# A four-layer decoder kernel: one program chooses the experts of four streams' eight tiles, behind the streams' rounds

## The edit

Stream programs of d1 and d2 end with the turned, normalized tiles. A new program, `pair_ends`, takes its turns behind the round's steps: `pick_experts` makes the logits of all eight tiles into one PSUM bank and chooses for all of them in one chain of VectorE operations, `route` counts and places, VectorE computes the shares (`expert_shares`) after the rows, and `expert_bias` adds the experts' bias to the eight tiles in two halves of four. In d2 the stream adds the cross attention's output into the tile kept for the whole kernel (`x_all`). A round has 36 steps in d1 (37 before) and 8 in d2 (12 before), and the first round's scatter issues 2 rows a step (4 before in d2, 1 in d1 both times), starting `PICK_STEPS + 2` steps behind the round (2 before).

```diff
-ROUND_STEPS = {"d1": 37, "d2": 12}
+ROUND_STEPS = {"d1": 36, "d2": 8}
+PICK_STEPS = {"m1": 1, "m2": 2}
...
+        g_flat = g4[:, :, :].rearrange("p j e -> p (j e)")
+        PT = STREAMS * T2
+        W_PICK = Work(PT, xg=None, xn=None, xnT=None, ctxT=None, qT=None, kT=None, soft=None, probsT=None, v_tm=None,
+                      t_a=g_flat.rearrange("p (a n) -> p a n", a=2), bigD=None, oraw=None, vbd0=None, stats=None, mv=None, rstd=None,
+                      veps=None, mlw=None, small=mlw[:, 5:10, :], peak=None)
+        W_PICK.logits, W_PICK.turned = g_flat[:, 0:64], g_flat[:, 64:128]
+        W_PICK.gT = t_b[0:E2, 0:2, :]
...
-                token_rows(D_, g, (t, "router"), W.xnT, C["router"], E1)
...
-                token_rows(D_, g, (t, "cent"), W.xnT, C["cent"], E2)
-                yield
-                b = D_.claim(pe, g, (t, "gT"), "act")
-                pe.wait_ge(READY.sem, READY.at(g, 1))
-                for j in range(T2):
-                    ins = tr(b[0:E2, P * j:P * j + P], W.g4c[:, j, 0:E2])
-                D_.fill(g, (t, "gT"), ins)
-                yield
-                b = D_.claim(pe, g, (t, "bias"), "dve")
-                D_.wait_read(pe, g, (t, "gT"))
+
+            def pick_experts(name, g):
+
+                t, E = ("l1m" if name == "m1" else "l2m"), EXPERTS[name]
+                b = D_.claim(pe, g, ((t, STREAMS), "logits"), "dve")
+                for s in range(STREAMS):
+                    D_.wait_read(pe, g, ((t, s), "xnT"))
+                    for j in range(T2):
+                        k = T2 * s + j
+                        ins = mm(b[:, E * k:E * k + E], tile(HALF[s].xnT, j), C["router" if name == "m1" else "cent"])
+                D_.fill(g, ((t, STREAMS), "logits"), ins)
+                yield from pause(PICK_STEPS[name])
+
+            def expert_bias(g):
+                t = ("l2m", STREAMS)
+                SHARES = sig("m2_shares", 1)
+                pe.wait_ge(SHARES.sem, SHARES.at(g, 0))
+                for i in range(2):
+                    b = D_.claim(pe, g, (t, "gT", i), "act")
+                    for j in range(TPG):
+                        ins = tr(b[0:E2, P * j:P * j + P], gates2[:, PT * g + TPG * i + j, :])
+                    D_.fill(g, (t, "gT", i), ins)
+                yield
                 wait_load(pe, "b2b3", 0, 2)
-                for j in range(T2):
-                    ins = mm(b[:, P * j:P * j + P], W.gT[:, P * j:P * j + P], b2sb[:, :])
-                D_.fill(g, (t, "bias"), ins)
+                for i in range(2):
+                    b = D_.claim(pe, g, (t, "bias", i), "dve")
+                    D_.wait_read(pe, g, (t, "gT", i))
+                    for j in range(TPG):
+                        ins = mm(b[:, P * j:P * j + P], W_PICK.gT[:, i, P * j:P * j + P], b2sb[:, :])
+                    D_.fill(g, (t, "bias", i), ins)
...
-                pe.wait_ge(made.sem, own.stop // T2)
+                pe.wait_ge(made.sem, part + 1)
...
+            def pair_ends(name, g):
+                yield from pick_experts(name, g)
+                yield from route(name, g)
+                if name == "m2":
+                    yield from expert_bias(g)
+
             def four_streams(program, d, name):
                 take_turns(*(behind(rounds(program, d, s), LAG * (s // HALVES)) for s in range(STREAMS)),
-                           behind(route(name, 0), LAG + ROUND_STEPS[d]))
-                take_turns(route(name, 1))
+                           behind(pair_ends(name, 0), LAG + ROUND_STEPS[d]))
+                take_turns(pair_ends(name, 1))
...
-                SH = stage("d2", "shift", s)
-                act.wait_ge(SH.sem, SH.at(g, 1))
-                run(own, W.g4b[:, :, 0:E2], W.g4[:, :, 0:E2], ACT.Exp, stage("d2", "exp", s))
-                yield
-                evac(D_, own, g, (t, "gT"), W.gT, N2, rows=slice(0, E2))
+
+            def pick_experts(own, name, g):
+                if name == "m2":
+                    D_.wait_read(act, g, (("l2m", STREAMS), "logits"))
+                    run(own, W_PICK.turned, W_PICK.logits, ACT.Exp, sig("m2_exp", 1))
+                yield from pause(PICK_STEPS[name])
+
+            def expert_bias(own, g):
+                for i in range(2):
+                    evac(D_, own, g, (("l2m", STREAMS), "gT", i), W_PICK.gT[:, i, :], rows=slice(0, E2))
...
-                b = D_.take(dve, g, (t, "router"))
-                lg = W.g4[:, :, 0:E1]
-                D_.done(own, g, (t, "router"), V.tensor_copy(lg, heads(b[:, 0:T2 * E1], T2)))
-                own.sync()
-                first_max(own, W, lg, E1, hot1[:, tiles, :], sig("m1_hot", 0))
...
-                add_out(own, g, (("l2x", s), "out"), W.xg)
-                norm_stats(own, g, W.xg, ph, W)
-                yield
-
-                t = ("l2m", s)
-                norm_scale(own, g, W.xg, xn_keep[:, tiles, :], ph, 2, XN, W)
-                yield
-                b = D_.take(dve, g, (t, "cent"))
-                D_.done(own, g, (t, "cent"), V.tensor_scalar(W.g4[:, :, 0:E2], heads(b[:, 0:T2 * E2], T2), -1.0, 88.0, ALU.mult, ALU.min))
-                own.sync()
-
-                own.did(V.memset(W.small[:, 6, 0:1], 0.0), stage("d2", "shift", s))
-                EC = stage("d2", "exp", s)
-                dve.wait_ge(EC.sem, EC.at(g, 1))
-                gt, g2 = W.g4[:, :, 0:E2], W.g4b[:, :, 0:E2]
+                b = D_.take(dve, g, (("l2x", s), "out"))
+                D_.done(own, g, (("l2x", s), "out"), V.tensor_tensor(x_all[:, tiles, :], W.xg, heads(b[:, 0:N2], T2), ALU.add))
+                own.sync()
+                norm_stats(own, g, x_all[:, tiles, :], ph, W)
+                yield
+
+                norm_scale(own, g, x_all[:, tiles, :], xn_keep[:, tiles, :], ph, 2, XN, W)
+                yield
+
+            def pick_experts(own, name, g):
+                tiles, E = pair_tiles(g), EXPERTS[name]
+                key = (("l1m" if name == "m1" else "l2m"), STREAMS), "logits"
+                gt, g2 = by_tile(W_PICK.logits, E), by_tile(W_PICK.turned, E)
+                b = by_tile(D_.take(dve, g, key), E)
+                if name == "m1":
+                    D_.done(own, g, key, V.tensor_copy(gt, b))
+                    own.sync()
+                    first_max(own, W_PICK, gt, E1, hot1[:, tiles, :], sig("m1_hot", 0))
+                    yield
+                    return
+                D_.done(own, g, key, V.tensor_scalar(gt, b, -1.0, 88.0, ALU.mult, ALU.min))
+                yield
+                EC = sig("m2_exp", 1)
+                dve.wait_ge(EC.sem, EC.at(g, 0))
                 own.did(V.tensor_scalar(g2, g2, 1.0, None, ALU.add))
                 own.sync()
                 own.did(V.reciprocal(gt, g2))
                 own.sync()
                 one1 = hot2[0][:, tiles, :]
-                first_max(own, W, gt, E2, one1)
+                first_max(own, W_PICK, gt, E2, one1)
                 own.sync()
                 own.did(V.scalar_tensor_tensor(g2, one1, -2.0, gt, ALU.mult, ALU.add))
                 own.sync()
                 one2 = hot2[1][:, tiles, :]
-                first_max(own, W, g2, E2, one2)
+                first_max(own, W_PICK, g2, E2, one2)
                 own.sync()
                 both = both2[:, tiles, :]
                 own.did(V.tensor_tensor(both, one2, one1, ALU.add), sig("m2_hot", 0))
-                own.sync()
-                share, total = W.g4c[:, :, 0:E2], W.small[:, 2, 0:T2]
+                yield
+
+            def expert_shares(own, g):
+                tiles, gt = pair_tiles(g), by_tile(W_PICK.logits, E2)
+                both, share = both2[:, tiles, :], gates2[:, tiles, :]
+                total, part_of = W_PICK.small[:, 2, 0:PT], W_PICK.small[:, 3, 0:PT]
                 own.did(V.tensor_tensor(share, both, gt, ALU.mult))
                 own.sync()
                 own.did(V.tensor_reduce(total, share, AX, ALU.add))
                 own.sync()
-                own.did(V.reciprocal(W.small[:, 3, 0:T2], total))
-                own.sync()
-                own.did(V.tensor_tensor(share, share, bc(W.small[:, 3, 0:T2].unsqueeze(2), [P, T2, E2]), ALU.mult), stage("d2", "ready", s))
-                own.sync()
-                own.did(V.tensor_copy(gates2[:, tiles, :], share))
-                yield
-                yield
-                b = D_.take(dve, g, (t, "bias"))
-                settle(dve)
-                D_.done(own, g, (t, "bias"), V.tensor_tensor(x_all[:, tiles, :], W.xg, heads(b[:, 0:N2], T2), ALU.add))
-                own.sync()
+                own.did(V.reciprocal(part_of, total))
+                own.sync()
+                own.did(V.tensor_tensor(share, share, bc(part_of.unsqueeze(2), [P, PT, E2]), ALU.mult), sig("m2_shares", 1))
+                own.sync()
+
+            def expert_bias(own, g):
+                yield
+                for i in range(2):
+                    b = D_.take(dve, g, (("l2m", STREAMS), "bias", i))
```

(70 more changed lines are left out.)

## What the kernel has to compute

```python
# layer 1, feed-forward
logits = h @ router_w
expert_idx = jnp.argmax(logits, axis=-1)
for e in range(E):
    ...
    out = out + jnp.where((expert_idx == e)[..., None], y, 0.0)
...
# layer 2, feed-forward
gates = jax.nn.sigmoid(u @ centroids.T)
topk_vals, topk_idx = jax.lax.top_k(gates, TOP_K)
mask = jnp.zeros_like(gates).at[jnp.arange(n)[:, None], topk_idx].set(topk_vals)
gates = mask / jnp.sum(mask, axis=-1, keepdims=True)
h = jax.nn.gelu(jnp.einsum('nd,edf->enf', u, W1) + b1[:, None, :], approximate=False)
outs = jnp.einsum('enf,efd->end', h, W2) + b2[:, None, :]
out = jnp.einsum('ne,end->nd', gates, outs)
```

## Baseline

| what | before |
|---|---|
| time, median of 3 runs | 1589.04 us (1586.34 to 1589.16) |
| the profiled execution's own time, and its span | 1583.29 us, 1581.5 us |
| mean granted clock of TensorE | 0.795 |
| busy share of the span: TensorE matmul, VectorE, ScalarE, GpSimd | 68%, 61%, 33%, 28% |
| 790 to 805 us (d2, end of the first round): busy of 15.0 us | TensorE 2.23, VectorE 11.84, ScalarE 1.44, GpSimd 0.00; granted clock 0.50 |
| 805 to 820 us (d2, the first count): busy of 15.0 us | TensorE 11.22, VectorE 9.46; granted clock 0.50 |
| 865 to 880 us (d2, end of the second round): busy of 15.0 us | TensorE 4.96, VectorE 11.04, ScalarE 1.62; granted clock 0.50 |
| 880 to 895 us (d2, the second count): busy of 15.0 us | TensorE 11.22, VectorE 4.85; granted clock 0.50 |

### Profiler output for the unedited kernel

The page is one execution under the profiler, slowest core; times in us unless marked ns, Lnnn a source line. Parts: engine busy times, 40 slices in busy tenths (PEclk is TensorE's granted clock), DMA queues, the critical chain, the costliest instruction groups (busy, mean ns, idle before and its releaser), DMA issues.

```text
span 1581.5 us, 27085 instructions
## 1 busy us (share of the span) xinstructions
PE 1083.3 (68%) x10287; PEld 881.9 (56%) x10287; DVE 961.1 (61%) x2664; ACT 527.6 (33%) x1141; POOL 437.1 (28%) x575
## 2 busy tenths in 40 slices
PE   4626534894878949395646358768799899898552
PEld 2515413763667626395535247657677677676451
DVE  6595877566665676323677401178697797796711
ACT  1534534461634525031202035402513315125120
POOL 2021101041431414203324130077152251341223
PEclk7656565995969969597757579979999999899676
DMA  9000100000000000273000148610000000002053
GB/s 309 14 14 1 34 1 7 2 15 1 2 12 11 8 1 1 107 235 131 25 16 19 53 161 267 204 26 17 16 2 1 8 2 8 1 1 107 11 142 88
DMA packets 66288, 82.22 MB, mean 52 GB/s; under 512 B 17705, under 2 KB 53233, under 8 KB 65905
## 3 DMA queue, kind: packets, MB, share of 16 engines
q1 hardware_dynamic: 62064, 72.09, 14.6%
q0 software_dynamic: 4096, 8.40, 1.8%
HBM read 65.13 MB, written 15.34 MB: 51 GB/s over the span
## 4 chain that ended last, share of the span: by engine, by line
PE 47%; DVE 27%; ACT 7%; DMA 6%; POOL 6%; issue 5%; SPq 0%; DVEq 0%; POOLq 0%; ACTq 0%
PE psum L545 38%; PE psum L549 9%; DMA region_a<-e_dram 4%; POOL sorted_dram L2439 2%; DVE stats L1455 2%; DVE region_b L2056 1%; DVE soft L1843 1%; DVE mx L1846 1%; ACT L1132 1%; POOL sorted_dram L2497 1%; ACT mT L1142 1%; POOL region_a L2501 1%; ACT region_b L1142 1%; DVE mv L1459 1%; DVE region_b L1455 1%
## 5 line engine op out<-in xcount | busy, mean ns | idle before, releaser
L545 PE MATMUL psum<-xnT,wd 128*128 128x256 f32 x568 | 149.2, 416 | 6.0 <-DVE soft L1843 4.5
L2326 POOL TENSOR_TENSOR veps<-mv,eps 128x2 f32<-128x2 f32 (+1 forms) x60 | 12.5, 208 | 432.4 <-DVE mv L1459 432.2
L545 PEld LDWEIGHTS psum<-xnT,wd 128*128 128x128 f32 x568 | 113.7, 208 | 27.5 <-DVE soft L1843 8.1
L1132 ACT ACTIVATE soft<-soft 128x512 f32<-128x512 f32 (+1 forms) x110 | 67.0, 616 | 165.0 <-POOL soft L2374 143.9
L549 PE MATMUL psum<-consts,xn 128*128 128x128 f32 x88 | 25.8, 403 | 140.2 <-DVE xn L1465 139.6
L2374 POOL TENSOR_TENSOR soft<-soft,mx 128x512 f32<-128x512 f32 x64 | 66.7, 1042 | 148.5 <-DVE mx L1846 148.5
L545 PE MATMUL psum<-region_b,region_a 128*128 128x128 f32 (+1 forms) x696 | 93.9, 294 | 17.3 <-DMA region_a<-e_dram 16.4
L2416 POOL TENSOR_TENSOR region_b<-t_a,t_b 128x256 f32<-128x256 f32 x128 | 92.2, 727 | 38.9 <-DVE t_b L2045 32.2
L545 PEld LDWEIGHTS psum<-region_b,region_a 128*128 128x128 f32 (+1 forms) x696 | 85.0, 205 | 25.3 <-DMA region_a<-e_dram 21.3
L549 PEld LDWEIGHTS psum<-consts,xn 128*128 128x128 f32 x88 | 14.9, 170 | 150.5 <-issue 139.5
L1136 ACT ACTIVATE probsT<-psum 128x512 f32<-128x512 f32 (+1 forms) x134 | 71.1, 557 | 83.1 <-PE psum L549 82.5
(11 more groups left out here) (462 smaller groups left out, 2837.3 us busy)
## 6 DMA issues: line engine op xcount, KB each, us to landing
region_a<-e_dram SPq DMA_DIRECT2D x39, 514.0 KB, 4.6
region_a<-e_dram SPq DMA_DIRECT2D x19, 768.0 KB, 5.2
wd<-wd_dram SPq DMA_DIRECT2D x1, 4454.0 KB, 24.2
region_b<-e_dram SPq DMA_DIRECT2D x1, 4096.0 KB, 13.6
y_sorted_dram<-region_b SPq DMA_DIRECT2D x58, 64.0 KB, 4.3
region_b<-sorted_dram SPq DMA_DIRECT2D x13, 256.0 KB, 3.1
sorted_dram<-hpad SPq DMA_DIRECT2D x1, 3072.0 KB, 13.1
region_c<-sorted_dram SPq DMA_DIRECT2D x12, 256.0 KB, 3.6
```

The lines of the kernel that those rows point to most:

```text
L545: return nc.tensor.matmul(o, l, r, start=start, stop=stop)
L1132: own.did(nc.scalar.activation(o, i, f, **k), sig_)
```

## Expected

The prediction took VectorE alone to set the pace where the change acts. Its terms, 14 + 14 + 6 + 5 = 39 us less, gave 1550 us, 8 times in 10 between 1537 and 1563.

## Timing with the edit

The kernel now needs 2.8% less time.

| | before | after |
|---|---|---|
| time, median of 4 runs each, same chip | 1589.10 us (1586.34 to 1589.37) | 1541.67 us (1540.44 to 1544.99) |
| ratio after to before, 95% interval | | 0.9719 (0.9697 to 0.9742) |
| time of the profiled execution, its span | 1583.29 us, 1581.5 us | 1544.99 us, 1543.2 us |
| mean granted clock of TensorE | 0.795 | 0.799 |
| VectorE instructions, busy | 2664, 961.1 us | 2494, 934.5 us |

The account below looks back on a forecast made before the run.

Parts of the forecast that it names:

- The bound: Second stage, end of each round: VectorE alone sets the pace, four streams' choices one after the other, 18.5 us before the count.
- The 4.5 us from the first choice to the count: Second stage, merged chain: some sixteen operations of 0.22 us, a wait for ScalarE and a longer reciprocal before the count.
- End of the second layer's last round: Second stage, second round: one chain on 64 columns replaces four, 14 us less, wholly on the chain.
- the piece of 48 matmuls and 10.65 us: Second stage, TensorE behind the choices: the prediction took all 10.65 us for the count.
- End of the second layer's first round: Second stage, first round: the same 14 us go, and 6 us are added for projections going ahead of the count.
- the order: Second stage, first round: the next round's projections go ahead of the count, covering part of count and slots, 6 us.
- shares and bias leave the path: Second stage: shares and bias fall behind the slots, under the scatter; no separate size given.
- The first layer: First stage: one chain of six operations needs about 2 us instead of 4.5, 2.5 us less at each of two rounds.
- The way to end slower: Both stages: engines stall inside the next round, counts waited for in full, late bias on path, about 1594 us; slower 0.03.

## Looking back

### Why the time fell, and where the forecast was right and wrong

The time fell from 1589.1 to 1541.7 us because VectorE's choice of experts, on which TensorE's count waited, became short and, at the end of the first rounds, left the path. Runs show three parts. The place: the first round's choice, count and rows moved behind the first operations of the next round, where TensorE, VectorE and ScalarE work on different things; with the choice put ahead of the next round again and all else left, the kernel took 18.5 ± 2.3 us longer. The merging: four dependent chains on VectorE became one, and in the second layer's last round the time from the first choice to the count fell from 18.5 to 4.6 us; with two chains in the place of one the kernel took 9.0 ± 2.6 us longer. The bias: with the shares and the experts' bias put back ahead of that round's count it took 8.3 ± 2.3 us longer. Merging was undone by half only, and the shares lie inside the 18.5 us, so the three are not a sum.

- The bound, VectorE alone at the end of each round of the second layer, was right. TensorE waited for it, and VectorE's instruction count set the time: operations on 64 columns took 220 to 224 ns, those on 16 columns 170 to 176 ns. With two chains of 32 columns (192 ns an operation) 9.0 ± 2.6 us were lost, 4.6 of them in the stretches that the edit touches.
- The 4.5 us from the first choice to the count, worked out from sixteen operations of 0.22 us, was right: 4.59 us.
- End of the second layer's last round, forecast 14 us, measured 14.9. The agreement is partly luck and hides two things that were not forecast. Between the choice and the scatter 17.7 us went (35.25 to 17.59), because the sixteen matmuls of the bias, 3.7 us, also left the path, which the forecast named and gave no price; shares and bias put back ahead of the count cost 6.6 us in that stretch and 8.3 ± 2.3 us of the time. And 2.8 us were given back: from the last norm's start to the first choice it took 5.66 us before and 8.42 after. Half of that, 1.4 us, lies between the end of the last turning and the choice (0.69 us before, 2.12 after), where the one chain waits for the logits of all four streams. The rest lies ahead of the turning and comes from where the stretch is cut: before, GpSimd was scattering eight rows of the first round when the last norm's first variance was ready, 3.66 us before the norm began, and the norm's four starts then followed each other within 2.83 us (860.02 to 862.85); after they keep step with VectorE, within 3.98 us (835.95 to 839.93).
- The step that failed there: the piece of 48 matmuls and 10.65 us was called the count. It was 16 matmuls of the bias and 32 of the count, 7.0 us. The chain joins pieces of one engine and line; the timeline, which keeps operands apart, would have shown it.
- End of the second layer's first round: forecast 14 us for merging and 6 for the order, measured about 11 for all but the order and 12 for the order (77.9 us before, 66.8 with the choice still ahead of the next round, 55.0 after). The sum of 20 was near to the 23 measured, its terms were not. Of the 11, 3.5 us are no merging: with 2 rows of the first round's scatter a step instead of 4, GpSimd no longer keeps the next round's last norm waiting (that stretch 15.79 us before, 12.26 where neither these rows nor the bias stand in it). The forecast gave this slower pace nothing; no run puts the pace back alone. The order was under-sized because only part of the count was credited. In fact the choice itself (796.50 to 800.37) lies beside the projections, the rows (809.42 to 814.7) beside the turning of probabilities, and the count directly behind the projections, where it takes 3.64 us at a granted clock of 0.93 against 6.98 us at 0.50 behind the second round. TensorE's timeline after and the windows after (columns: window, us, busy us of TensorE's matmuls, its weight loads, VectorE, ScalarE and GpSimd, granted clock, DMA share, GB/s) show that:

```profile
805.75 3.64 PE L559 MATMUL psum<-region_b,consts 128*128 128x8 f32 x32
```

```profile
800.00:805.00 5.00, 4.76 (x31) 4.09 (x29) 4.76 (x14) 2.22 (x7) 0.00 (x0) 1.00 0.02 5
805.00:810.00 5.00, 4.77 (x39) 4.29 (x38) 2.61 (x10) 0.46 (x3) 0.00 (x0) 0.93 0.00 0
...
849.00:856.00 7.00, 6.92 (x32) 6.83 (x32) 0.04 (x1) 0.00 (x0) 5.47 (x6) 0.50 0.17 56
```

Ahead of 805.75 TensorE had no idle time, ahead of 848.96 it had idled 4.63 us. The Trainium skill, page "TensorE: Matmul & The Clock Gate", section "What's actually happening", names two levels, 1.2 and 2.4 GHz; the two durations of the same 32 matmuls, a ratio of 1.9, agree.

- That shares and bias leave the path, as forecast, held for the last round only. The first round's bias stands on the chain of the next round, 3.7 us ahead of its output projections (828.68 to 832.39). Moved to the end it shortened that stretch by 4.0 us and lengthened the following one by 1.7; in the time nothing was to be seen.
- The first layer: forecast 2.5 us at each of two rounds, measured 5.3 and 0.5. The size was right and the reason wrong. With the choice ahead of the next round, merged or not, the end of the first round took 12.4 and 12.9 us, so 4.8 of the 5.3 us come from the place. At the second round the chains of before overlapped the logits of the streams behind them (3.4 us for all), and the one chain cannot: 5.87 us became 5.36.
- The way to end slower, engines that stall inside the next round until all that was gained is given back (1594 us), did not come about: from the first to the second norm of the second layer's second round, where choice and count are inserted, it took 31.35 us, 31.23 before. A wait in full came only with the next round begun two steps later, so that the choice went ahead of it: TensorE waited 4.60 us for the choice and counted for 6.96 us ahead of the projections. Even so, and with the bias on the path, the kernel took 1558.4 us.
- The forecast of 1550 us was 8 too long: by place 3 us in the second layer's first round, 1 in its last, 1 in the first layer. The other 2 to 4 us are no more than alike code differs by between executions, and nothing is shown about them.

### What to carry to other kernels

Short chains of small dependent operations are worth merging across streams, since four times the columns cost 28 to 29% more time here; subtract what the wait for the slowest stream's input costs (1.4 us here, against 13.9 saved from the first choice to the count). Then look for the place: putting it behind the next round's first steps was worth more at the ends of the first rounds than the rest of the change (16.6 against 11.6 us in the trace, 3.5 of the latter from the scatter's slower pace), and one step of the issue order in the first layer and two in the second decided it. Ask of every engine what stands ahead of the critical operation in its order: eight scattered rows on GpSimd, 28% busy, held back a norm by 3.66 us. Split a piece of the chain by its operands in the timeline before giving it a name and a price.

### What the runs showed of the hardware

A reciprocal on VectorE grows much faster with its width than the other operations: 253, 352 and 553 ns on 16, 32 and 64 columns, about 6.2 ns a column ((553 - 253)/48), where an operation on two tensors needs about 1 ((224 - 175)/48). Sixteen bias matmuls with 8 rows of contraction took 3.71 us after (828.68 to 832.39), the sixteen projections with 128 rows and as many columns right behind them 3.57 (to 835.96), both at a granted clock of 0.50: the fewer rows saved nothing.

Alike code in stretches that no edit touches takes different times in different executions, and the granted clock differs too. The windows of the changed kernel's first layer, of two of its profiles, first:

```profile
380.00:410.00 30.00, 22.37 (x168) 14.19 (x168) 20.01 (x43) 15.42 (x39) 7.30 (x7) 0.73 0.01 1
```

and second:

```profile
380.00:410.00 30.00, 22.54 (x196) 14.58 (x197) 21.92 (x45) 17.00 (x41) 9.28 (x9) 0.86 0.01 1
```

In the same 30 us TensorE issues 196 matmuls instead of 168, at a granted clock of 0.86 instead of 0.73. The first layer's untouched stretch took 173.24 us there instead of 175.95, and over all profiles with that code 173.2 to 178.4; the changed kernel's times range over 15 us. Edits worth 2 or 3 us were not to be told from this with ten runs.
